# Value projection of a cross attention in units of one key tile, two of them among the score units

**Profile.** One profiled execution on the slowest core, in us unless ns is written; L12 is line 12 of the kernel. 1 busy time (PEld: TensorE's weight loads), 2 busy tenths in 40 slices (PEclk: granted clock), 3 DMA queues, 4 the chain that ended last, 5 costly groups with the idle time before them and its releaser, 6 DMA issues. The chain is left out here.

```text
span 1254.7 us, 32628 instructions
## 1 busy us (share of the span) xinstructions
PE 1159.7 (92%) x13923; PEld 1039.4 (83%) x13923; DVE 687.3 (55%) x1131; ACT 572.9 (46%) x965; POOL 416.8 (33%) x377
## 2 busy tenths in 40 slices
PE   4799999999999999999999999977889999989779
PEld 4789989899999999999999998866677677877568
DVE  6555745656656647637557564536655322455743
ACT  4465545555554555555555556435642232212410
POOL 5622423333433324324233232636345122123000
PEclk9899998999997999989999989979979999989889
DMA  6946665585485475565765853319512431246014
GB/s 203 200 108 156 154 128 133 122 178 136 100 199 138 88 173 139 125 140 141 157 139 125 172 120 81 81 67 265 214 72 82 145 95 43 90 146 239 3 67 181
DMA packets 62871, 167.61 MB, mean 134 GB/s; under 512 B 24920, under 2 KB 36648, under 8 KB 59656
## 3 DMA queue, kind: packets, MB, share of 16 engines
q1 hardware_dynamic: 59704, 159.35, 50.5%
q0 software_dynamic: 1872, 5.13, 1.1%
q10 hardware_dynamic: 1152, 1.05, 0.2%
HBM read 75.08 MB, written 11.05 MB: 69 GB/s over the span
## 5 line engine op out<-in xcount | busy, mean ns | idle before, releaser
L513 DVE TENSOR_REDUCE xa_mx<-xa_sc 128x2 f32<-128x804 f32 x256 | 243.4, 991 | 43.1 <-PE xa_sc L675 43.0
L466 ACT ACTIVATE xa_pt<-xa_sc 128x1024 f32<-128x1024 f32 (+1 forms) x224 | 205.7, 961 | 97.2 <-PE xa_sc L691 97.1
L691 PE MATMUL xa_sc<-xa_queries,xa_keys 104*128 104x128 f32 (+1 forms) x1664 | 221.9, 285 | 11.9 <-ACT xa_pt L466 9.7
L691 PEld LDWEIGHTS xa_sc<-xa_queries,xa_keys 104*128 104x128 f32 (+1 forms) x1664 | 204.8, 197 | 26.4 <-ACT xa_pt L466 16.2
L600 PE MATMUL xa_pj<-xa_ctx_hi,xa_wk 128*128 128x400 f32 (+1 forms) x512 | 158.4, 351 | 0.5 <-DVE xa_qst L540 0.2
L600 PE MATMUL xa_pj<-xa_wv,xa_ctx_hi 128*128 128x256 f32 (+1 forms) x832 | 155.2, 285 | 0.1
L350 POOL TENSOR_TENSOR xa_kst_lo<-xa_wk,xa_kst_hi 128x400 fp32r<-128x400 f32 x64 | 67.3, 1052 | 236.4 <-ACT xa_kst_hi L419 236.3
L675 PE MATMUL xa_sc<-xa_keys,xa_queries 96*128 96x402 f32 x512 | 135.5, 367 | 10.6 <-DMA xa_keys<-xa_kst_hi 7.5
L345 POOL TENSOR_TENSOR xa_ctx_lo<-xa_raw,xa_ctx_hi 128x1600 fp32r<-128x1600 f32 (+1 forms) x32 | 115.7, 3617 | 78.0 <-DVE xa_ctx_hi L506 75.3
L600 PEld LDWEIGHTS xa_pj<-xa_wv,xa_ctx_hi 128*128 128x128 f32 (+1 forms) x832 | 126.2, 184 | 7.8 <-issue 6.3
L702 PE MATMUL xa_op<-xa_pt,xa_values 128*32 128x64 f32 x6656 | 119.6, 234 | 0.3 <-ACT xa_pt L466 0.3
(11 more groups left out here) (344 smaller groups left out, 1742.7 us busy)
## 6 DMA issues: line engine op xcount, KB each, us to landing
xa_keys<-xa_kst_hi SPq DMA_DIRECT2D x256, 200.2 KB, 6.0
xa_keys<-xa_kst_lo SPq DMA_DIRECT2D x128, 200.2 KB, 5.4
xa_raw<-in_ctxT SPq DMA_DIRECT2D x15, 1601.0 KB, 8.9
gf_w<-in_gf_w SPq DMA_DIRECT2D x12, 1024.0 KB, 7.1
moe_ex<-in_moe_ex SPq DMA_DIRECT2D x8, 1088.0 KB, 18.0
xa_queries<-xa_qst SPq DMA_DIRECT2D x96, 32.0 KB, 4.3
moe_slots_in<-in_moe_empty SPq DMA_DIRECT2D x1, 2967.0 KB, 25.6
moe_xs<-moe_slots_in SPq DMA_DIRECT2D x23, 129.0 KB, 2.1
```

Source lines behind the costliest of these rows:

```text
L466: nc.scalar.activation(PT[ptslot(step)][0:rows, 0:nt], SC[bank(step)][0:rows, 0:nt], ACT.Exp, scale=float(D0) ** -0.5).then_inc(ex_done, 1)
L513: nc.vector.tensor_reduce(mx[:, u // 2, 2 * (u % 2):2 * (u % 2) + 2], SC[bank(step)][:, :, 0:MXN], AX.X, ALU.max).then_inc(mx_done, 1)
L691: last = mm(SC[bank(step)][0:rows, kk, a * P:(a + 1) * P], KS[:, 2 * a + h, kt * P:kt * P + rows], QS[b % 2][:, 2 * a + h, :], start=True, ...
```

**Timings so far.**

| what | before |
|---|---|
| median of 2 runs | 1253.87 us (1251.84 to 1255.89) |
| profiled execution | 1256.52 us, span 1254.7 us |
| busy over the span: PE, weight loads (PEld), DVE, ACT, POOL | 1159.7, 1039.4, 687.3, 572.9, 416.8 us |
| 140 to 820 us, cross attention: PE, PEld, DVE, ACT, POOL | 666.07, 624.36, 396.79, 363.86, 243.40 us |
| granted TensorE clock from 140 to 820 us | 0.96 of full speed |

**Computes.**

```python
x = x + _L0_xattn_ref(_layernorm(x), ctx_1024, ...)   # ctx_1024: (16, 1601, 256)

def _L0_xattn_ref(query, context, Wq, bq, Wkv, bkv, Wout, bout):
    q = query @ Wq + bq
    kv = (context @ Wkv + bkv).reshape(B, LC, H, D, 2)
    k, v = kv[..., 0], kv[..., 1]          # then heads first
    scores = jnp.einsum('bhid,bhjd->bhij', q, k) * SCALE
    attn = jax.nn.softmax(scores, axis=-1)
    out = jnp.einsum('bhij,bhjd->bhid', attn, v)
    return out @ Wout + bout               # then heads last, before Wout
```

**Change tried.** The values of a batch are projected in thirteen units of one key tile instead of seven units of up to two. In the first half of a batch tiles 0 to 6 are projected (before, 0 to 7), in the second half tiles 7 to 12 (before, 8 to 12). Three of them stand ahead of `mt` (before, two units, that is four tiles), two between `mt` and the first score unit (before, one unit: two tiles in the first half, the narrow tile in the second), and one each behind the second and the third score unit as far as they reach (before, a unit of two tiles behind the first, in the first half alone). The last batch, whose list holds other projections, keeps its counts.

```diff
+AROUND_MAXIMA = 3, 5
@@ def xattn_phase
-    out += fill + chain[:2] + [("mt", b, h, 0)] + chain[2:3]
+    before_mt, before_st = AROUND_MAXIMA if chain[0][0] == "V" else (2, 3)
+    out += fill + chain[:before_mt] + [("mt", b, h, 0)] + chain[before_mt:before_st]
+    chain = chain[before_st:]
     for g in range(7):
         out.append(("st", b, h, g))
-        if g == 0:
-            out += chain[3:]
+        if g in (1, 2):
+            out, chain = out + chain[:1], chain[1:]
         out += late.get(g, [])
         out += [("pv", b, h, u) for u in WEIGHED_AFTER.get(g, ())]
@@ def xattn_order
-    o = ... + V(0, 0, 4) + K(0, 1) + V(0, 4, 7) + split(1)
+    o = ... + V(0, 0, 8) + K(0, 1) + V(0, 8, KT) + split(1)
-        o += xattn_phase(b, 0, K(b + 1, 0), V(b + 1, 0, 4), {1: e} | queries, between[0])
-        o += xattn_phase(b, 1, K(b + 1, 1) + w, V(b + 1, 4, 7), ...)
+        o += xattn_phase(b, 0, K(b + 1, 0), V(b + 1, 0, 7), {1: e} | queries, between[0])
+        o += xattn_phase(b, 1, K(b + 1, 1) + w, V(b + 1, 7, KT), ...)
@@ ScalarE, k == "V"
-                    for kk in range(nt):
-                        ins = nc.scalar.activation(vdst[:, kk], vsrc[:, kk], ACT.Copy)
-                    ins.then_inc(free["V"], 1)
+                    nc.scalar.activation(vdst, PJ[bank(step)][0:rows, 0:D].rearrange("p (h s) -> p h s", s=D0), ACT.Copy).then_inc(free["V"], 1)
@@ TensorE, k == "V"
-                    for kk in range(2 if u < 6 else 1):
-                        kt = 2 * u + kk
...
-                        last = split_product(dst[0:rows, kk * D:(kk + 1) * D], ...)
-                    last.then_inc(full["V"], 1)
+                    rows = P if u < KT - 1 else KLAST
+                    cs = slice(u * P, u * P + rows)
+                    split_product(dst[0:rows, 0:D], ...).then_inc(full["V"], 1)
```

More of the change, by code:

```diff
@@ L72, in xattn_order @@
     split = lambda b: [("cv", b, 0, u) for u in range(2)] if b < B else []
-    o = split(0) + K(0, 0)[:2] + [("Q", 0, 0, 0)] + K(0, 0)[2:] + V(0, 0, 4) + K(0, 1) + V(0, 4, 7) + split(1)
+    o = split(0) + K(0, 0)[:2] + [("Q", 0, 0, 0)] + K(0, 0)[2:] + V(0, 0, 8) + K(0, 1) + V(0, 8, KT) + split(1)
     for b in range(B):
@@ L87, in xattn_order @@
         w = [("W", b // 2 - 1, 0, u) for u in range(2)] if b and b % 2 == 0 else []
-        o += xattn_phase(b, 0, K(b + 1, 0), V(b + 1, 0, 4), {1: e} | queries, between[0])
-        o += xattn_phase(b, 1, K(b + 1, 1) + w, V(b + 1, 4, 7), {1: split(b + 2)[:1], 4: split(b + 2)[1:]} | split_early, between[1])
+        o += xattn_phase(b, 0, K(b + 1, 0), V(b + 1, 0, 7), {1: e} | queries, between[0])
+        o += xattn_phase(b, 1, K(b + 1, 1) + w, V(b + 1, 7, KT), {1: split(b + 2)[:1], 4: split(b + 2)[1:]} | split_early, between[1])
     return o + [("E", B - 1, 0, 0)] + [("W", T - 1, 0, u) for u in range(2)]
@@ L420, in _ @@
                 elif k == "V":
-                    nt = 2 if u < 6 else 1
-                    rows = P if u < 6 else KLAST
+                    rows = P if u < KT - 1 else KLAST
                     act.wait_ge(full["V"], nth(*step))
@@ L428, in _ @@
                         act.wait_ge(init, INIT_VALUES)
-                    vdst = V[b % 2][0:rows, 2 * u * VROW:(2 * u + nt) * VROW].rearrange("p (k h s) -> p k h s", k=nt, s=VW)[:, :, :, 0:D0]
-                    vsrc = PJ[bank(step)][0:rows, 0:nt * D].rearrange("p (k h s) -> p k h s", k=nt, s=D0)
-                    for kk in range(nt):
-                        ins = nc.scalar.activation(vdst[:, kk], vsrc[:, kk], ACT.Copy)
-                    ins.then_inc(free["V"], 1)
+                    vdst = V[b % 2][0:rows, u * VROW:(u + 1) * VROW].rearrange("p (h s) -> p h s", s=VW)[:, :, 0:D0]
+                    nc.scalar.activation(vdst, PJ[bank(step)][0:rows, 0:D].rearrange("p (h s) -> p h s", s=D0), ACT.Copy).then_inc(free["V"], 1)
                 elif step == ("as", 0, 0, 0):
@@ L447, in _ @@
                 elif k == "lh":
-                    act.wait_ge(full["V"], nth("V", B - 1, 0, 6))
+                    act.wait_ge(full["V"], nth("V", B - 1, 0, KT - 1))
                     act.wait_ge(free["N"], EARLY_TILES)
@@ L503, in _ @@
                         if u == 1:
-                            dve.wait_ge(full["V"], nth("V", b - 1, 0, 6))
+                            dve.wait_ge(full["V"], nth("V", b - 1, 0, KT - 1))
                         for ch in range(CH):
@@ L628, in _ @@
                         pe.wait_ge(wv_lo, 1)
-                    for kk in range(2 if u < 6 else 1):
-                        kt = 2 * u + kk
[L631 to L634, removed]
-                    last.then_inc(full["V"], 1)
+                    rows = P if u < KT - 1 else KLAST
+                    cs = slice(u * P, u * P + rows)
+                    split_product(dst[0:rows, 0:D], [(ctx_hi[:, ch, cs], ctx_lo[:, ch, cs]) for ch in range(CH)],
+                                  [(wv[0][:, ch, :], wv[1][:, ch, :]) for ch in range(CH)]).then_inc(full["V"], 1)
                 elif k == "Q":
```

**Forecast.** TensorE, at work nearly all the time in cross attention, was taken as the bound, with only its short waits able to change. Terms -9.3 + 6.9 + 4.2 = +1.8 us gave a forecast of 1255 us, range 1249 to 1260.

**Effect.** Faster: a run takes 1.4% less time than it did.

The kernel took 1235.84 us (median of 2 runs, 1233.85 to 1237.84), against 1253.87 before: a ratio of 0.9855, with a 95% interval of 0.9813 to 0.9898. That is 18.0 us faster; no change that matters was forecast, and the time lies outside the range of 1249 to 1260. The profiled execution's span fell from 1254.7 to 1236.0 us, by 18.7 us. Cross attention's last copy of the weighed values starts at 834.9 us before and at 814.5 after, 20.4 us earlier, so the gain lies there; behind it the kernel after takes 1.7 us longer.

A forecast was written before the change was run, and what follows sets the result against it.

The forecast's parts named there:

- the two waits: Second half of a batch: first score unit's 0.26 us and third's 0.36 go, 0.62 us in each of 15 batches, 9.3 us.
- 6.9 us for the transpose: Maxima's transpose: TensorE arrives before the maxima and waits some 0.3 us in 23 halves, a cost of 6.9 us.
- 4.2 us for the query projection: Odd batches: query projection takes the bank held by the sums' spread, waits about 0.6 us in 7 batches, 4.2 us.
- slack: Seven second halves with the output projection in front of the transpose: TensorE's earlier arrival there was to cost nothing.
- Its sum, +1.8 us: Whole kernel: -9.3 for score-unit waits, +6.9 for the transpose, +4.2 for the query projection; no change that matters.
- only TensorE's short waits could change: Cross attention: TensorE works nearly all the time; its work cannot change, as every matmul, eviction and size stays.

**Why the prediction was wrong.**

**The main cause.** Before, TensorE waited twice at the start of the score stage of each second half, 0.26 us ahead of the first score unit and 0.36 ahead of the third, and in six of the second halves of batches 2 to 13 its granted clock then fell from 1.00 to 0.5 (from 2.4 to 1.2 GHz) for 3.4 to 13.7 us, each time 0.8 to 1.3 us after the third unit's loads began. Those six halves took 21.1 us more than the ones at full clock. The change puts a second full tile ahead of the first score unit and the narrow tile behind the second; both waits go, and the clock stood at 1.00 in the score stage of all second halves of batches 2 to 13. Cross attention ended 20.4 us earlier, and the kernel's time fell by 18.0 us.

**How that is shown.** The counts of falls are those of one profiled execution each, the times medians. Useless matmuls put into the wait of the third unit, in the kernel before, made it faster, 1241.45 us against 1256.62 measured beside it, without a fall in a second half. One-tile units in all the old places, with both waits, gave 1.0058 times the time of before, five falls. Six tiles in the second half with both waits left in: 1264.1 us, six falls. Five tiles with neither wait: 1236.07 us, none; the kernel before took 1257.45 us beside these two. With the third unit's wait alone the kernel took 1246.38 us: its second halves took 0.52 us longer than in the kernel after, 7.8 us in fifteen, and two falls came. With the first unit's wait alone no fall came (0.14 us of it in a run of 1238.78 us; 0.26 in the run with useless matmuls). So in these runs it took the two together to bring five or six falls, and neither the size of the units nor the number of tiles does it.

**What was right: the waits.** The prediction took the two waits off the score units, and they went. It charged 6.9 us for the transpose, which now comes before the maxima are ready; the trace after has 7.8 us in 23 waits, against 0.8 in one before. It charged 4.2 us for the query projection, which now takes the bank that the reciprocal holds; it was 3.2 us in 7 waits. In second halves with an output projection it saw slack, and missed that a value unit there now waits for that projection's bank: 5.6 us in 7 waits. Its sum, +1.8 us, stands beside the +0.36 us for two batches that were measured at full clock, +2.7 us for 15: small, and less than a sixth of the change, which went the other way. That the sum came so near is in part luck. In those two batches the idle time ahead of the transposes rose by 0.5 us (from 0.5 to 1.0), where the prediction's 6.9 us make 0.9 for two batches, and that ahead of the value tiles' weight loads by 0.7 (from 1.0 to 1.7), where it had nothing: one term was too large, one was missing.

**The step that failed.** The prediction said that only TensorE's short waits could change, since every matmul stays as it is, and its sum has no term for the clock. That took the duration of a matmul to be fixed. But the profile before had it otherwise: the granted clock was 0.96 of full speed from 140 to 820 us, and its row of 40 slices, 31.4 us each, has 8, 7, 8 and 8 tenths in the slices that begin at 188, 376, 533 and 721 us, where the four longest falls stand, and 9 in the slices around them. 4% of 680 us is 27 us, more than the 20.4 us of waits, lost and gained, that were added up. The term was left out of the sum instead of being sought out: which stretch has a clock below 1.00, and what TensorE did ahead of it. What the runs showed in its place: six second halves of the kernel before took 21.1 us more than others with the same matmuls, at a clock of 0.62 to 0.86, and this time went.

The lost clock of the six stretches, length times one less the granted clock, is 15.18 x 0.34 + 12.49 x 0.14 + 16.01 x 0.38 + 15.20 x 0.34 + 12.49 x 0.14 + 15.21 x 0.34 = 25.1 us, and 21.1 us were measured. Part of the difference is a wait of full clock that is gone in the four longest falls, 0.36 us each ahead of the seventh score unit; the rest was not worked out. By the Trainium skill ("TensorE: Matmul & The Clock Gate", "Terms") the penalty is the throttled time times one less the granted share, so about 25 us as an estimate; the trace agrees within 4 us, on the low side. The same page ("A second HAM failure mode: psum-queue depth-cycling") tells of a kernel whose TensorE micro-idles between groups of matmuls so often that its clock swings between its two levels; the trace before agrees, with waits of 0.26 and 0.37 us and a clock that went between 1.00 and 0.5.

**What stays open.** Why the clock fell in six of the second halves and not in the others, which have the same waits, the runs do not tell. Nor do they part the third unit's wait from the place: in every kernel without that wait some other work, a value tile or the useless matmuls, stands between the second and the third score unit, so it is not shown whether the 0.36 us without work or the run of score units with nothing else between them counts. In the second half of batch 15, which has a list of its own and which no run changed, the third unit waits 0.36 us and the first next to nothing; a fall of 3.4 us stands there in six of the eight kernels, before and after among them. A fall of 3.4 us in the first half of batch 2 stands in both kernels (at 168.2 us before, 165.5 after) and is not explained.

**What to carry to other kernels.**

Read the granted clock of each stage before adding up waits: where it is below 1.00 on an engine that is busy 98% of the time, the loss may be larger than all waits together, and a short wait can cost many times its length: here 1.57 to 5.09 us a fall, after 0.62 us of waits. Short waits close together, here two of 0.26 and 0.36 us among the first score units, are worth filling with any work that is at hand, even where the work itself saves nothing; here useless matmuls were enough to gain 1.2%. A sum of waits stays useful for what a change does at one clock: here it had +1.8 us and +2.7 were measured, though two of its terms were off in opposite ways.

**What the runs showed of the hardware that was not expected.**

- TensorE's clock fell to 0.5 for 3.4 to 13.7 us with TensorE busy for 10.46 of the 10.93 us of such a stretch at full clock; each fall cost 1.57 to 5.09 us.
- A single wait of 1.01 us ahead of the transpose of the maxima brought no fall in eight second halves; 0.26 and 0.36 us at both ends of two score units came with five or six falls in fifteen.
- The falls of the kernel before began not in a wait but 0.8 to 1.3 us after the second one had ended, with TensorE at work.
- Adding 6 matmuls of 256 columns to 15 halves lowered the time from 1256.62 us (the kernel before, beside it) to 1241.45 us.
